# Second attention: output projection at step 4, value products two key blocks at a time

## The edit

Where two operations stand in the list.

The value products of the twelve blocks, so far one in each of the steps 2 to 13, are now taken at steps 2, 4, 6, 8, 10, 12 and 13 by the table `PV_AT`, mostly two blocks together. The output projection of the second half of the pair before last, and VectorE's addition of it, move from step 3 to step 4; both read `OUT_AT[1]`. No operation is added or dropped.

```diff
+    PV_AT = {2: (0,), 4: (1, 2), 6: (3, 4), 8: (5, 6), 10: (7, 8), 12: (9, 10), 13: (11,)}
...
-    SUMS_AT, NORM_AT, OUT_AT = 7, (9, 1), (11, 3)
+    SUMS_AT, NORM_AT, OUT_AT = 7, (9, 1), (11, 4)
...
-                    if before is not None and m >= 2:
-                        pv(before, 1 - p, m - 2, uses)
+                    if before is not None:
+                        for b in PV_AT.get(m, ()):
+                            pv(before, 1 - p, b, uses)
```

## The computation

```python
q, k, v = split_heads(q), split_heads(k), split_heads(v)   # b=4, heads=16, n=1024, 64
q, k = apply_rope(q), apply_rope(k)
k = concatenate([pm, k], axis=2); v = concatenate([pm, v], axis=2)
scores = where(causal, einsum('bhid,bhjd->bhij', q, k) * scale, min)
attn = softmax(scores, axis=-1)
out = einsum('bhij,bhjd->bhid', attn, v)
return out.transpose(0, 2, 1, 3).reshape(b, n, -1) @ w_out.T
```

## The kernel as it stood

| what | value |
|---|---|
| median of 3 runs | 2877.7 us (2874.68 to 2878.0) |
| profiled execution, its own time | 2876.7 us |
| its span | 2874.3 us |
| granted TensorE clock, mean | 0.955 |
| busy share of the span: PE, DVE, ACT, POOL | 89%, 75%, 56%, 14% |
| from 1450 to 1550 us (second attention): PE, DVE, ACT, POOL busy | 98.79, 91.77, 54.95, 22.85 of 100 us |
| granted clock from 1450 to 1550 us | 1.00 |

### Profiler output for the unedited kernel

The page is one execution under the profiler, slowest core; times in us unless marked ns, Lnnn a source line. Parts: engine busy times, 40 slices in busy tenths (PEclk is TensorE's granted clock), DMA queues, the critical chain, the costliest instruction groups (busy, mean ns, idle before and its releaser), DMA issues. The chain is left out here.

```text
span 2874.3 us, 46482 instructions
## 1 busy us (share of the span) xinstructions
PE 2566.0 (89%) x14656; PEld 1450.5 (50%) x14656; DVE 2144.6 (75%) x3564; ACT 1621.7 (56%) x2716; POOL 412.6 (14%) x544
## 2 busy tenths in 40 slices
PE   4788888888586589999999999999999969999998
PEld 2111111111553345555555555555555548888888
DVE  5999999999665699888988899888998632222232
ACT  2899999999331145555555555555555434444343
POOL 0000000000332222221222112221222000000000
PEclk7899999999897789999999999999999979999999
DMA  5411011100000100000000000000000010000000
GB/s 158 95 34 34 21 29 33 33 16 1 2 8 9 43 21 12 21 20 20 19 11 20 20 20 10 20 20 20 20 10 20 1 66 5 5 5 5 5 5 8
DMA packets 37991, 66.48 MB, mean 23 GB/s; under 512 B 4957, under 2 KB 22502, under 8 KB 37386
## 3 DMA queue, kind: packets, MB, share of 16 engines
q1 hardware_dynamic: 37898, 65.24, 8.1%
HBM read 37.70 MB, written 10.49 MB: 17 GB/s over the span
## 5 line engine op out<-in xcount | busy, mean ns | idle before, releaser
L357 DVE TENSOR_REDUCE s_neg_max<-s_scores 128x1 f32<-128x1024 f32 x512 | 598.3, 1215 | 37.5 <-PE s_scores L298 30.3
L382 ACT ACTIVATE s_exps<-s_scores,s_neg_max 128x1024 f32<-128x1024 f32 x512 | 568.8, 1113 | 59.2 <-DVE s_neg_max L357 55.9
L1202 ACT ACTIVATE s_exps<-s_scoresT 128x512 f32<-128x512 f32 (+3 forms) x640 | 279.5, 466 | 263.8 <-PE s_scoresT L1083 132.6
L1290 DVE TENSOR_REDUCE s_max<-s_scores 128x1 f32<-128x132 f32 (+7 forms) x512 | 369.8, 752 | 42.2 <-PE s_scores L1053 38.2
L298 PE MATMUL s_scores<-s_q_stack,s_k_stack 96*128 96x512 bf16 x1024 | 315.0, 394 | 84.9 <-ACT s_exps L382 50.2
L1330 DVE TENSOR_TENSOR s_exp_sum<-s_exp_sum,s_exps 128x1024 f32<-128x1024 f32 (+4 forms) x384 | 344.0, 896 | 14.2 <-PE s_outT L1105 7.2
L1079 PE MATMUL s_scoresT<-s_q,s_kHH 128*128 128x512 f32 (+3 forms) x768 | 329.5, 429 | 3.6 <-ACT s_exps L1202 1.6
L1583 ACT ACTIVATE s_hT<-s_ps_h,s_b 128x512 f32<-128x512 f32 x288 | 193.0, 688 | 232.7 <-PE s_ps_h L1516 231.9
L1670 DVE SCALAR_TENSOR_TENSOR s_acc<-s_ps_o,s_gates,s_acc 128x128 f32<-128x128 f32 x256 | 72.1, 345 | 308.7 <-PE s_ps_o L1529 308.7
L312 PE MATMUL s_post_acc<-s_exps,s_v_scaled 128*32 128x512 f32 x2048 | 277.3, 615 | 22.5 <-ACT post L372 21.8
L298 PEld LDWEIGHTS s_scores<-s_q_stack,s_k_stack 96*128 96x128 bf16 x1024 | 61.1, 98 | 427.7 <-ACT s_exps L382 376.9
(11 more groups left out here) (196 smaller groups left out, 3789.6 us busy)
## 6 DMA issues: line engine op xcount, KB each, us to landing
s_h_batch<-hT SPq DMA_DIRECT2D x32, 512.0 KB, 3.3
s_q_stack<-q_parts SPq DMA_DIRECT2D x48, 192.0 KB
s_k_stack<-k_parts SPq DMA_DIRECT2D x48, 192.0 KB
s_w<-qkv_wT SPq DMA_DIRECT2D x32, 192.0 KB, 2.4
k_parts<-s_qk_parts SPq DMA_DIRECT2D x40, 128.0 KB, 2.4
q_parts<-s_qk_parts SPq DMA_DIRECT2D x24, 128.0 KB, 2.4
s_w<-w1T SPq DMA_DIRECT2D x1, 2304.0 KB, 9.0
s_w<-w2T SPq DMA_DIRECT2D x1, 2304.0 KB
```

The source lines that it names most:

```text
L357: nc.vector.tensor_reduce(nm[:, u % RING, h:h + 1], ps[n % RING][:], AX, ALU.max, negate=True).then_inc(max_ready, 1)
L382: nc.scalar.activation(e[:, u % RING, h, :], ps[n % RING][:], ACT.Exp, bias=nm[:, u % RING, h:h + 1], accum_out=den[:, u % RING, h:h + 1]) ...
L1202: nc.scalar.activation(out[:, 0:n_q], stp[r][:, 0:n_q], ACT.Exp, scale=SCALE).then_inc(st_free, 1)
L1290: last = nc.vector.tensor_reduce(dst, src, AX, ALU.max)
```

## Timing with the edit

Change in run time: +4.2%.

The changed kernel takes 2996.25 us (median of 4 runs, 2991.57 to 3000.15) against 2876.31 us: 1.0416 times the time before, 95% interval [1.0398, 1.0434]. That is 119.9 us, or 3.9 us in each of the 31 turns in which a pair's scores and the products of the pair before it run together.

What follows compares the result with a forecast made beforehand. TensorE sets the time (98.8 of 100 us), VectorE close at 91.8. Step 5 2.0 us late, 0.5 given back, 0.2 to 0.5 at step 11: net 1.5 to 2.0 in 31 turns, 47 to 62, slightly less taken: 2926 us (2860 to 2950).

Steps and rivals of the forecast that it cites:

- the first wait: Step 4, before the second score tile: TensorE waits about 1.7 us for the buffer of VectorE's first maxima.
- the ring of buffers: Two score buffers tie TensorE to VectorE; without step 3's covering work, step 5 begins 2.0 us late; slower 0.79.
- The second wait: Step 4, before the output projection: 0.8 us, while VectorE adds 1.2 us and reduces half of a 1.41 us row.
- The clock: Step 4, behind the waits: projection 1.04 us and two value products 1.4 us; no term for a falling clock.
- The gain from pairing: Three groups of value products disappear per turn (steps 3, 5, 9), each saving 0.24 us of switches: 0.7 us.
- The new wait of 0.24 us, at step 12: After a shorter step 11, TensorE probably waits for maxima by 0.2 to 0.5 us.
- The other side that it considered: VectorE runs ahead, step 4 waits vanish, switches and old wait give 1.0 us a turn: 2846 us; faster 0.16.

## Review

### Why the prediction had the direction but not the size

**The main cause.** The move of the output projection from step 3 to step 4 makes TensorE wait for VectorE at step 4. The score products, the q, k, v projections and the output projection share two PSUM buffers, and the two buffers needed there are released by VectorE's maxima, which stood in its list behind an addition of exponentials. In one turn the waits are 1.90 and 1.47 us, and the granted TensorE clock then falls from 1.00 to 0.50 for about 3.15 us of work. Moved alone, the projection made the kernel 85.6 us slower (2960.32 against 2874.74 us); value products by two alone cost 21.9 us (2896.6); both together 119.9 (2996.25 against 2876.31). With VectorE's additions of steps 3 and 4 put behind the maxima, and nothing else altered, the changed kernel took 2876.22 us, as the kernel before (ratio 1.0003, [0.9985, 1.002]): the first wait went, the second fell to 0.53 us, and the clock stayed at 1.00. That shows the order of VectorE's list to be what TensorE waited for. Part of that gain is that the addition of 776 elements, one of those put later, now began just ahead of a GpSimd instruction and took 0.98 us, where it had taken 1.92 in the changed kernel, begun within one.

**Slower, through the ring of buffers: right.** The prediction followed both engines through step 4 and found a wait of about 1.7 us in front of the second score tile and 0.8 in front of the projection, released by the first maxima and then by those of the tile before. Both were there, with those releasers, at 1.90 and 1.47 us.

**The second wait was mis-sized: 0.8 forecast, 1.47 measured.** The prediction took VectorE's addition of 520 elements at its old duration, 1.2 us. It now took 1.76, because it started while GpSimd's multiplication (2.87 us, until 1541.21) still ran, and ended at 1541.76. In the kernel before, GpSimd's instruction was this:

```profile
1533.86 2.91 POOL L1392 TENSOR_TENSOR s_t_sin<-s_t_sin,s_rope 128x1024 f32<-128x1024 f32 x1 [0.16 <-POOL s_kL L1403]
```

It ended at 1536.77, the addition at 1537.33; so in both kernels the addition ended 0.55 to 0.56 us behind GpSimd. At step 12 of the changed kernel, with no GpSimd instruction running, an addition of 520 elements took 0.70 us. The 1.21 us seen before was therefore a wait with the work behind it, and an earlier start made it longer instead of ending it sooner. The Trainium skill, page "SBUF — State Buffer", section "SBUF: two separate sides", says that VectorE with two SBUF inputs and a GpSimd operation that reads SBUF share a port pair under an exclusive lock, held for the whole instruction, so that the later one blocks. The trace agrees by those two distances of 0.55 and 0.56 us. By contrast, the three maxima of step 3, which read PSUM, took 1.09 us in the kernel before while GpSimd's instruction ran (from 1534.44), and the three of step 8 in the changed kernel took 1.09 us with GpSimd idle (from 1557.22).

**The clock was left out, the step that failed worst.** The prediction added the projection (1.04 us) and two value products (1.4) at full clock behind the new waits, 2.44 us together; they took 3.77 (1542.55 to 1546.32). The projection lasted 2.07 us instead of 1.16 before, and the two value products 1.83. With the waits filled by repeated score products the projection lasted 1.15, the same two value products 1.31, the granted clock stayed at 1.00 and the time fell by 48.6 us, to 2947.64, which is 1.57 us in each of 31 turns; the mean turn of the second attention shortened by 1.42 us, from 44.37 to 42.95. The section "Part 1: The HAM clock gate" of the page "TensorE: Matmul & The Clock Gate" of the Trainium skill says that the clock has a full and a half rate and that recent activity of the array decides; the 0.50 behind the waits and the 1.00 with them filled agree. With the projection moved alone, waits such as 0.99 and 1.49 us with one tile between them brought the clock down in 13 of 20 turns. In the other 7 it held, and from the projection there to that of the next turn were about 1.5 us less (42.39 against 43.90 us in the mean, where the second wait was 1.35 us). With the value products by two alone, waits of 0.50 and 0.66 us did not bring it down.

**The gain from pairing was too large: 0.7 us a turn forecast, about 0.4 found.** The prediction took a transposed-score product of 0.50 us, against 0.39 for the next, for the price of coming from a value product. At the start of step 6, behind a step 5 that has lost its value product, there is none in front, and it lasts 0.50 us all the same: behind a score tile it starts as slowly. Where two value products stand together the pair takes 1.87 us instead of 2.02, which saves 0.15. For the whole turn the saving is read from the run with the additions behind the maxima: its mean turn of 40.31 us, less its waits of 0.60 and 0.24, leaves 39.47, and the one before of 40.29, less its wait of 0.41, leaves 39.88.

In the mean over the turns between 1250 and 2100 us the sum of the changed kernel is: waits 1.86 + 1.41 + 0.24, less the old 0.41, clock about 1.4, less pairing about 0.4, which is 4.1 us; the turn grew from 40.29 to 44.37 us, by 4.1. The new wait of 0.24 us, at step 12, had been forecast at 0.2 to 0.5.

So the forecast of 1.5 to 2.0 us a turn (its own terms add up to 1.7 to 2.0) left out 1.4 us of clock and had the waits at step 4 too short by 0.8 us in the mean (1.86 and 1.41 against 1.7 and 0.8); its range of 2860 to 2950 us lay under the 2996 measured. The other side that it considered, on which VectorE runs ahead once TensorE is slower elsewhere and the waits vanish, did not come: in 100 us VectorE was busy 85 instead of 92, because it in its turn stood 1.58 us for the projection.

**What stays open.** Why value products by two alone cost 21.9 us is told only by that run's trace: new waits of 0.68 us at step 4 and 0.24 at step 12, less what pairing saves, and a turn longer by 0.63 us. No run took these waits away by themselves. Why the clock fell behind the same waits in 13 of 20 turns and held in 7 was not tested either, and the new order of VectorE's list was not tried in the kernel before.

### What to carry to other kernels

Before work is taken out of a step of the busiest engine, see which buffer its next operation needs and when the other engine's list reaches the release: work that does not need that release covers the wait, and without it the wait lies open. Put the reading that releases a shared buffer ahead of work that nobody waits for at that moment; in the changed kernel that alone was worth 120 us (2996.25 to 2876.22). And price new waits on TensorE with the clock behind them, which here added about 1.5 us to 3.3 us of waiting in each turn.

### What the hardware showed that was not expected

Two waits of 0.99 and 1.49 us, with 0.94 us of work between, were followed by a granted clock that fell to 0.50 in one turn of the run with the projection moved alone (0.50 from 1531.3 us on), and by a clock that stayed at 1.00 two turns later, behind waits of 0.99 and 1.48 us. And the duration that the trace gives a VectorE addition held its wait for GpSimd: the same addition of 776 elements took 1.84 us when it started in the middle of a GpSimd instruction and 0.98 us when it started just ahead of one.
